# Four-stage model block: loads divided anew between the two queues, normalisations of three stages on ScalarE, and new orders on all engines

**Trace summary.** How to read it: one execution, slowest core, us unless ns; L and a number is a source line. 1 busy time by engine, 2 the same in 40 slices (tenths; PEclk the granted TensorE clock), 3 DMA queues, 4 the chain that set the end, 5 groups by cost and what they waited for, 6 DMA issues and landing times.

```text
span 929.0 us, 20220 instructions
## 1 busy us (share of the span) xinstructions
PE 850.7 (92%) x7172; PEld 679.0 (73%) x7172; DVE 667.8 (72%) x2175; ACT 527.9 (57%) x1053; POOL 579.2 (62%) x777
## 2 busy tenths in 40 slices
PE   0576777799999999999999999999999999999995
PEld 0354545487887878787888878787878788888885
DVE  1346688988879787878879787878787877576342
ACT  0445656656565666756566666667555655445342
POOL 1104565676666858594857758584848686755645
PEclk9987969999999999999999999999999999999998
DMA  8310100000000000010000000000100000000001
GB/s 251 106 46 13 63 12 24 1 24 2 12 13 24 13 24 12 2 36 2 24 13 24 13 24 13 24 13 1 35 2 12 13 2 12 1 13 1 12 1 35
DMA packets 20694, 22.56 MB, mean 24 GB/s; under 512 B 2416, under 2 KB 14320, under 8 KB 20464
## 3 DMA queue, kind: packets, MB, share of 16 engines
q1 hardware_dynamic: 15568, 15.39, 5.0%
q10 hardware_dynamic: 5024, 5.87, 2.2%
HBM read 8.67 MB, written 4.19 MB: 14 GB/s over the span
## 4 chain that ended last, share of the span: by engine, by line
PE 78%; POOL 7%; DVE 4%; issue 3%; ACT 3%; ACTq 2%; DMA 1%; POOLq 0%; SPq 0%; DVEq 0%
PE bank L928 21%; PE bank L905 6%; PE bank L910 5%; PE bank L911 5%; PE bank L912 5%; PE bank L907 5%; PE bank L906 5%; PE bank L313 2%; PE bank L230 2%; PE bank L380 2%; PE bank L338 2%; PE bank L353 2%; ACTq L1230 2%; DVE dx L458 1%; PE bank L718 1%
## 5 line engine op out<-in xcount | busy, mean ns | idle before, releaser
L968 POOL TENSOR_TENSOR wstage<-gu,cw 128x512 f32<-128x512 f32 x176 | 231.1, 1323 | 83.9 <-PE bank L928 37.5
L928 PEld LDWEIGHTS bank<-wd_sb,wstage 128*128 128x128 f32 (+1 forms) x1792 | 221.9, 191 | 21.9 <-issue 9.8
L928 PE MATMUL bank<-wd_sb,wstage 128*128 128x128 f32 (+1 forms) x1792 | 229.5, 276 | 0.6 <-POOL wstage L968 0.5
L941 ACT ACTIVATE sil<-bank 128x512 f32<-128x512 f32 (+1 forms) x224 | 133.0, 594 | 146.1 <-PE bank L907 133.2
L956 DVE TENSOR_TENSOR gu<-bank,sil 128x512 f32<-128x512 f32 x176 | 120.3, 684 | 85.7 <-POOL wstage L968 49.6
L905 PE MATMUL bank<-xh,wg_lo 128*128 128x512 f32 (+1 forms) x224 | 106.6, 476 | 0.9 <-ACT xs L573 0.6
L910 PE MATMUL bank<-xh,wu_lo 128*128 128x512 f32 (+1 forms) x224 | 88.7, 396 | 0.9 <-ACT sil L941 0.9
L911 PE MATMUL bank<-xl,wu_hi 128*128 128x512 f32 (+1 forms) x224 | 88.5, 395 | 0.0
L907 PE MATMUL bank<-xh,wg_hi 128*128 128x512 f32 (+1 forms) x224 | 88.5, 395 | 0.0
L912 PE MATMUL bank<-xh,wu_hi 128*128 128x512 f32 (+1 forms) x224 | 88.5, 395 | 0.0
L906 PE MATMUL bank<-xl,wg_hi 128*128 128x512 f32 (+1 forms) x224 | 88.4, 395 | 0.0
(11 more groups left out here) (192 smaller groups left out, 1882.1 us busy)
## 6 DMA issues: line engine op xcount, KB each, us to landing
swapped<-k_lin SPq DMA_DIRECT2D x32, 128.0 KB, 2.1
swapped<-q_lin SPq DMA_DIRECT2D x32, 128.0 KB, 2.0
out<-xres SPq DMA_DIRECT2D x16, 256.0 KB, 2.5
cst<-consts SPq DMA_DIRECT2D x1, 1024.0 KB, 7.8
wstage<-wg ACTq DMA_DIRECT2D x1, 880.0 KB, 4.8
wstage<-wu SPq DMA_DIRECT2D x1, 880.0 KB, 4.9
wd_sb<-wd ACTq DMA_DIRECT2D x1, 832.0 KB, 7.0
xres<-x SPq DMA_DIRECT2D x2, 256.0 KB, 4.7
```

The source lines that it names most:

```text
L928: ins = pe.matmul(banks[4][:, i * P:(i + 1) * P], src[:, i * P:(i + 1) * P], wd_sb[0:m, j, :], start=(k == 0 and i == 0), stop=True, skip_ ...
L941: act.activation(sil[0:m, k % 2, :], banks[gate_bank(k)][0:m, :], ACT.Silu).then_inc(x_sil, 1)
L968: pool.tensor_tensor(gc[:, k % 3, :], gu[:, j % 2, :], cw[:, par, :], ALU.mult).then_inc(x_gc, 1)
```

**Timings so far.**

| | before |
|---|---|
| time, median of 3 | 930.92 us (928.86 to 931.48) |
| profiled execution, own time / span | 930.88 / 929.0 us |
| TensorE busy | 850.7 us (92%) |
| VectorE busy | 667.8 us (72%) |
| GpSimd busy | 579.2 us (62%) |
| ScalarE busy | 527.9 us (57%) |
| first matmul starts at | 30.23 us |
| chain that ended last | TensorE 78%, GpSimd 7%, VectorE 4%, ScalarE 3% |

**Computes.**

```python
def _layernorm(x, axis=-1, eps=1e-05):
    m = jnp.mean(x, axis=axis, keepdims=True)
    v = jnp.var(x, axis=axis, keepdims=True)
    return (x - m) / jnp.sqrt(v + eps)
...
x = x + _layernorm(_L0_attn_ref(_layernorm(x), ...))   # A: linear attention with random features, 16 heads
x = x + _layernorm(_L0_ffn_ref(_layernorm(x), ...))    # B: mixing stage: token shift, sigmoid gate, squared relu
x = x + _layernorm(_L1_attn_ref(_layernorm(x), ...))   # C: recurrence h = lam * h + bu over the tokens
x = x + _layernorm(_L1_ffn_ref(_layernorm(x), ...))    # R, X: router (top 2 of 8), experts of width 176, shared MLP
```

```python
scores = jax.nn.softmax(x @ gate_w.T, axis=-1)
topk_w, topk_i = jax.lax.top_k(scores, 2)
...
g = jax.nn.silu(jnp.einsum('td,edf->etf', x, w_gate)) * jnp.einsum('td,edf->etf', x, w_up)
expert_out = jnp.einsum('etf,efd->etd', g, w_down)
y = jnp.einsum('te,etd->td', combine, expert_out)
return y + swiglu(x, sw_gate, sw_up, sw_down)
```

**Modification.** Three things. The small weights and the third block of x are issued by SyncE; ScalarE issues wg, wd and then blocks 3 to 15 of x. The normalisations of B, C and R are done by `normalise_act` on ScalarE instead of `normalise` on VectorE, for all blocks. And the order of the steps is new on every engine, in `fill`, `steady` and `drain`; the matrix products, their operands and the number of steps between the stages stay. The line of `silu_table` writes a new column of `warm` each time.

```diff
@@ sync
             sp.dma_start(scl_sb[:, :], scl).then_inc(l_attn, 16)
+            sp.dma_start(wout_sb[:, :], wout).then_inc(l_attn, 16)
             load_x(sp, 1, 2, l_x[1])
+            load_x(sp, 2, 3, l_x[2])
+            for dst, src in ((wr_sb, wr), (wk_sb, wk), (wv_sb, wv), (mu_sb, mu)):
+                sp.dma_start(dst[:, :], src).then_inc(l_mix, 16)
+            for dst, src in ((wlb_sb, wlb), (bl_sb, bl), (wc_sb, wc), (dp_sb, dp), (gate_sb, gate)):
+                sp.dma_start(dst[:, :], src).then_inc(l_rec, 16)
...
@@ gpsimd, fill
                 root(pool, A.mv, A.rs, na.m, na.r, na.n, 3)
+                split_lo_pool(pool, 0)
+                root(pool, A.mv, A.rs, na.m, na.r, na.n, 4)
                 root(pool, A.ymv, A.yrs, nya.m, nya.r, nya.n, 0)
-                root(pool, A.mv, A.rs, na.m, na.r, na.n, 4)
                 add_residual(pool, A, 0, tmpa)
                 root(pool, Bp.mv, Bp.rs, nb.m, nb.r, nb.n, 0)
-                split_lo_pool(pool, 0)
...
@@ scalar
             act.wait_ge(l_consts, 32)
-            act.dma_start(wout_sb[:, :], wout).then_inc(l_attn, 16)
-            load_x(act, 2, NB, l_x[2])
-            for dst, src in ((wr_sb, wr), (wk_sb, wk), (wv_sb, wv), (mu_sb, mu)):
-                act.dma_start(dst[:, :], src).then_inc(l_mix, 16)
-            for dst, src in ((wlb_sb, wlb), (bl_sb, bl), (wc_sb, wc), (dp_sb, dp), (gate_sb, gate)):
-                act.dma_start(dst[:, :], src).then_inc(l_rec, 16)
             act.dma_start(wstage[:, :], wg).then_inc(l_gate, 16)
             act.dma_start(wd_sb[:, 0:NJ - 1, :],
                          wd[0:(NJ - 1) * P, :].rearrange("(j p) d -> p j d", p=P)).then_inc(l_down, 16)
             act.dma_start(wd_sb[0:LAST, NJ - 1, :], wd[(NJ - 1) * P:HF, :]).then_inc(l_down, 16)
+            load_x(act, 3, NB, l_x[3])
             act.wait_ge(s_prep, 1)
             act.wait_ge(a_ones, 1)

             def fill():
                 normalise_act(act, A, na, 0, xna)
+                split_hi_act(act, 0)
                 a_xt_act(act, 0)
                 a_raw_act(act, 0, 0)
                 normalise_act(act, A, na, 1, xna)
+                a_xt_act(act, 1)
+                a_raw_act(act, 0, 1)
                 a_squares_k_act(act, 0)
-                a_raw_act(act, 0, 1)
                 a_keys_act(act, 0)
-                a_xt_act(act, 1)
-                a_values_act(act, 0)
...
+                normalise_act(act, Bp, nb, 0, xnb)
...
             def steady(i):
+                if has(i + 2):
+                    normalise_act(act, C, ncx, i + 2, xnc)
...
+                if has(i + 1):
+                    normalise_act(act, R, nr, i + 1, xnr)
...
+                if has(i + 4):
+                    normalise_act(act, Bp, nb, i + 4, xnb)
...
@@ vector, steady
-                if has(i + 3):
-                    normalise(dve, C, ncx, i + 3, xnc)
...
-                if has(i + 2):
-                    normalise(dve, R, nr, i + 2, xnr)
...
-                if has(i + 5):
-                    normalise(dve, Bp, nb, i + 5, xnb)
```

More of the change, by code:

```diff
@@ L86, in build @@
         mhalf = sb("mhalf", [P, 8])
-        warm = sb("warm", [P, 1])
+        warm = sb("warm", [P, NB])
         l_consts, l_rope = sem("l_consts"), sem("l_rope")
-        l_x = [sem(f"l_x{i}") for i in range(3)]
+        l_x = [sem(f"l_x{i}") for i in range(4)]
         l_attn, l_mix, l_rec = sem("l_attn"), sem("l_mix"), sem("l_rec")
@@ L1110, in fill @@
[L1110 to L1119, removed]
-            def steady(i):
+            def steady(i):
+                if has(i + 1):
+                    root(pool, R.mv, R.rs, nr.m, nr.r, nr.n, i + 1)
+                if has(i - 2):
+                    add_residual(pool, X, i - 2, tmpx)
+                if has(i + 2):
+                    c_skip_pool(pool, i + 2)
+                if has(i):
+                    x_chunk_pool(pool, i, 3)
+                if has(i - 1):
+                    root(pool, X.ymv, X.yrs, nx.m, nx.r, nx.n, i - 1)
+                if has(i + 4):
+                    root(pool, A.ymv, A.yrs, nya.m, nya.r, nya.n, i + 4)
+                if has(i):
+                    x_chunk_pool(pool, i, 4)
+                if has(i + 2):
+                    root(pool, C.ymv, C.yrs, nyc.m, nyc.r, nyc.n, i + 2)
+                if has(i):
+                    x_chunk_pool(pool, i, 5)
+                if has(i + 4):
+                    add_residual(pool, A, i + 4, tmpa)
+                if has(i):
+                    x_chunk_pool(pool, i, 6)
+                    x_chunk_pool(pool, i, 7)
+                if has(i + 3):
+                    root(pool, Bp.ymv, Bp.yrs, nyb.m, nyb.r, nyb.n, i + 3, 4 * LN_EPS)
+                if has(i + 4):
+                    root(pool, Bp.mv, Bp.rs, nb.m, nb.r, nb.n, i + 4)
+                if has(i):
+                    x_chunk_pool(pool, i, 8)
+                if has(i + 3):
+                    add_residual(pool, Bp, i + 3, tmpb)
+                if has(i):
+                    x_chunk_pool(pool, i, 9)
+                if has(i + 2):
+                    add_residual(pool, C, i + 2, tmpc)
@@ L1124, in steady @@
                     x_chunk_pool(pool, i, 11)
-                    x_chunk_pool(pool, i, 12)
+                if has(i + 8):
+                    root(pool, A.mv, A.rs, na.m, na.r, na.n, i + 8)
                 if has(i + 3):
@@ L1128, in steady @@
                 if has(i):
+                    x_chunk_pool(pool, i, 12)
                     x_chunk_pool(pool, i, 13)
-                if has(i - 1):
-                    add_residual(pool, X, i - 1, tmpx)
-                if has(i + 3):
-                    c_skip_pool(pool, i + 3)
-                if has(i + 2):
[L1135 to L1139, removed]
@@ L1164, in steady @@
-                if has(i + 5):
-                    root(pool, Bp.mv, Bp.rs, nb.m, nb.r, nb.n, i + 5)
-            def drain():
+            def drain():
+                root(pool, R.mv, R.rs, nr.m, nr.r, nr.n, 13)
+                c_skip_pool(pool, 14)
+                add_residual(pool, X, 10, tmpx)
+                root(pool, X.ymv, X.yrs, nx.m, nx.r, nx.n, 11)
+                x_chunk_pool(pool, 12, 3)
+                x_chunk_pool(pool, 12, 4)
+                x_chunk_pool(pool, 12, 5)
+                root(pool, C.ymv, C.yrs, nyc.m, nyc.r, nyc.n, 14)
+                root(pool, Bp.ymv, Bp.yrs, nyb.m, nyb.r, nyb.n, 15, 4 * LN_EPS)
+                x_chunk_pool(pool, 12, 6)
+                x_chunk_pool(pool, 12, 7)
+                x_chunk_pool(pool, 12, 8)
+                add_residual(pool, Bp, 15, tmpb)
+                x_chunk_pool(pool, 12, 9)
+                add_residual(pool, X, 11, tmpx)
+                add_residual(pool, C, 14, tmpc)
@@ L1296, in fill @@
                 b_key_act(act, 1)
+                b_gate_act(act, 1)
+                a_squares_q_act(act, 3)
+                apply(act, A, nya, 2, ya, tmpa)
+                a_values_act(act, 4)
                 a_squares_k_act(act, 4)
-                apply(act, A, nya, 2, ya, tmpa)
+                normalise_act(act, A, na, 5, xna)
+                a_raw_act(act, 4, 1)
                 apply(act, Bp, nyb, 1, yb, tmpb)
-                a_values_act(act, 4)
+                apply(act, C, nyc, 0, yc, tmpc)
@@ L1301, in fill @@
+                normalise_act(act, Bp, nb, 2, xnb)
                 a_keys_act(act, 4)
-                apply(act, C, nyc, 0, yc, tmpc)
+                b_shift_act(act, 2)
+                a_query_act(act, 3)
+                normalise_act(act, C, ncx, 1, xnc)
                 a_xt_act(act, 5)
-                a_query_act(act, 3)
-                b_shift_act(act, 2)
-                silu_table(act)
+                c_front_act(act, 1)
+                c_gates_act(act, 1)
+                normalise_act(act, R, nr, 0, xnr)
@@ new lines, in steady @@
+            def steady(i):
+                if has(i):
+                    r_exp_act(act, i)
+                if has(i + 5):
+                    a_keys_act(act, i + 5)
+                if has(i + 3):
+                    b_shift_act(act, i + 3)
+                if has(i + 2):
+                    normalise_act(act, C, ncx, i + 2, xnc)
+                if has(i + 6):
+                    normalise_act(act, A, na, i + 6, xna)
+                if has(i + 4):
+                    a_query_act(act, i + 4)
+                if has(i + 2):
+                    c_front_act(act, i + 2)
+                if has(i):
+                    x_chunk_act(act, i, 0)
+                if has(i - 1):
+                    x_y_act(act, i - 1)
+                if has(i):
+                    x_chunk_act(act, i, 1)
+                if has(i + 2):
+                    c_gates_act(act, i + 2)
+                if has(i):
+                    x_chunk_act(act, i, 2)
+                    r_weights_act(act, i)
+                if has(i + 4):
+                    a_y_act(act, i + 4)
+                if has(i):
+                    x_chunk_act(act, i, 3)
```

(368 more changed lines are left out.)

634 lines of the change are left out of this document (161 added, 473 removed).

**Outcome.** The kernel now needs 1.1% less time.

The kernel after takes 918.94 us (917.44 to 923.32, five runs) against 930.92 us (927.16 to 931.48, five runs) before: 12.0 us less, ratio 0.9887, 95% interval 0.9854 to 0.9921. The profiled execution of the kernel after is the longest of its five (923.32 us), so its trace ends only 7.5 us ahead of the one before; times of the end are therefore taken from the medians, and the trace is used for where things happen.

A forecast was written before the change was run, and what follows sets the result against it. The prediction took TensorE to bound the kernel from about 200 to 880 us, VectorE being fullest in the fill. Sum: 930.9 - 15 (start) - 4 (fill) + 1 (swaps) = 913 us, range 903 to 921.

The forecast's parts named there:

- The start: Before the first matmul: with ScalarE's loads reordered, first transposes near 13 us, eviction near 16 instead of 31; about 15 us gained.
- The four issues: At the start on ScalarE: issuing wg, two parts of wd and then x would cost 4 to 6 us.
- The swaps: Swaps now sharing the transfer engines with the bulk loads: 1 us lost.
- VectorE's relief: Pipeline fill: some ten normalisations leave VectorE, the fullest engine there, for ScalarE; only 4 us of it counted as gain.
- The TensorE-bound part: From about 200 to 880 us: matrix products only reordered, so this part should keep its length.
- The gaps of 1.7 us a block: TensorE-bound part: normalisations delay ScalarE's evictions, gaps in 12 blocks eat the 19 us, ending at 933 us; slower 0.03.

**Why the prediction was right, and which terms were mis-sized.**

**The main cause.** The kernel is 12.0 us faster because TensorE starts 13.0 us sooner (first matmul at 17.25 instead of 30.23 us), of which about 4 are lost again to a late swap, and it starts sooner because the loads were divided anew between the two queues. With the new loads alone, orders and normalisations as before, the kernel takes 921.0 us, 9.1 less than before; with the new orders and normalisations but the old loads it takes 929.1, ratio 0.9995 (0.9979 to 1.0012). The remaining 2 us between the loads alone (921.0) and the full change (918.9) are not settled: the two intervals overlap (0.9884 to 0.9921).

**The start: forecast 15 us, measured 13.0 at the first matmul and 12.8 at the first eviction behind it (18.57 instead of 31.35).** The prediction read that ScalarE's first normalisation stood behind its own loads, where one small load had occupied the queue for 13.11 us behind the large load of x. This was right: with the large load last, the normalisation starts at 15.46 instead of 28.43. The four issues were put at 4 to 6 us; they took 7.6 (6.46 to 14.06), because the second part of wd occupies the queue for 5.09 us instead of 1.46. It stands right behind the same two large loads in both kernels, so they alone are not the reason. What differs is that the transfer engines are busy for 0.99 of that time after (319 GB/s), with SyncE's loads among others, and for 0.82 before (199 GB/s), where the load of x had landed; no run varies this alone. The start itself differs between runs: with the new loads the first matmul stood from 14.86 to 17.25 us in five traces, so the lead is 13.0 to 15.4 us. The Trainium skill, page "DMA: Bandwidth & Descriptors", section "Issuing engines are not separate DMA queues", says that issuing from several engines saves only the issuing engine's own time, "which is usually small relative to the DMA itself". By that rule the division would have brought little; in these traces the issuing engine's time is what counts: in the kernel before, ScalarE spent 13.11 us issuing one load of 64 KB.

**The swaps: forecast 1 us lost, measured about 4.** This term of the sum was too small by three. The prediction saw that the first swap (a copy within the chip that exchanges neighbouring rows, and that the keys of stage A need) would meet the bulk loads, but priced it like a slightly slower transfer. From issue to use it took 7.05 us instead of 2.07, with the transfer engines fully busy at 298 GB/s, and TensorE stood idle for 5.86 us ahead of the keys. Loading half of x some 55 us later brought the swap down to 2.28 us and the time to 915.5, 3.5 us less; the same on the old orders with the new loads brought 4.4 us. The Trainium skill, page "DMA: Bandwidth & Descriptors", section "Queues, rings and completion order", states that each transfer engine takes turns between the queues that have work for it, packet by packet. That agrees with a small swap that is slowed severalfold by the load on the other queue but does not wait for its end: the swap was used at 30.23 us, and the load, issued at 13.21, took 19.0 us to land. The loads before the swap on its own queue were not varied in any run.

**VectorE's relief: forecast 4 us gained, measured about none.** The prediction read that VectorE was the fullest engine of the fill and that three normalised tiles on the chain of waits took 2.76 us, and counted the move as a gain. It had no row that said how long TensorE waited for these tiles, and that was 1.4 us in the whole kernel before. The move alone, loads and orders as before, costs 18.7 us (948.7 us): TensorE then waits 17.3 us in all for ScalarE's normalisations of these stages, and 17 us are lost by the gate matmuls of block 1. The reading that fits, though no run isolates it: in the fill each block's chain runs through one engine after the other, and a 1.65 us piece ahead of other steps in ScalarE's fixed order delays these too. That VectorE was busier did not tell what the step would cost on ScalarE. Together with the new orders the loss is made good, and with the old loads no more than that (929.1 us). The new orders without the move did no better: with the normalisations put back on VectorE in the new orders, close behind their statistics, and the new loads kept, the kernel takes 946.9 us. Both of these runs hold for the places where I put the steps; better places were not searched, so what the move is worth in orders made for it stays open.

**The TensorE-bound part: forecast unchanged, and so it was.** A block takes 51.5 us from block 4 to 10 (373.1 to 682.1 us over six blocks) against 51.3 before (380.5 to 688.5), with ScalarE at 71.10 of 100 us instead of 64.48. The gaps of 1.7 us a block that the prediction gave as the way to a slower kernel did not come; 0.2 us a block did.

**The sum.** Start 13.0, swap -4, orders and normalisations 0.5 to 1 give about 10 us against the 18 forecast; 12.0 was measured, with an interval of the ratio that stands for 7 to 14 us. The terms come from single traces and from different runs, so they cannot be added to better than a few us. The forecast of 913 us (903 to 921) was right in direction and in its main cause, the start, and the time lies 2 us inside its upper end. That the range held owes something to its width, as the sum was wrong in two terms: it counted a busy engine's relief as time, and a contended transfer as almost free.

**What to carry to other kernels.**

Where the main engine idles until the first operands arrive, read what stands in the issuing engine's program ahead of its first computation: here a 64 KB load behind the large one held the engine for 13.11 us, while the large one itself took 0.86, so put the large one last or on another engine. Once the start moves, look which small transfers now fall into the bulk load, and hold back the part of the load that nobody needs yet: here that was worth another 4 us. While a pipeline fills, do not price a step by how busy its engine is: moved off the fuller engine alone, the normalisations cost 18.7 us here. Look first at how long the main engine waits for the step (1.4 us), and then at what stands behind it in the fixed order of the engine that gets it.

**What the runs showed of the hardware that I had not expected.**

The time that an issue occupies the queue is not set by the load and its neighbours alone: the second part of wd (48 KB), right behind the same two loads, took 1.46 us before, 5.09 in the kernel after and 3.91 with the new loads alone, while the load of 13 blocks of x, issued next in the last two, took 0.85. In the two slow cases the transfer engines were busy for 0.99 to 1.00 of the time, in the quick one for 0.82; no run varies this alone. ScalarE's normalisation of four tiles took 1.64 to 1.66 us at the start of these traces and in the stretch 400 to 500 us of the kernel after alike.
